# Gathering the adapter rows by eight small loads, and mixing the next batch item's matrix ahead of its updates

## What was changed

The B table is laid out by adapter in HBM. Instead of one load of all of it on SyncE's queue and GpSimd's copies, ScalarE reads the ids and issues eight loads, each with the adapter of one item (1 KB for each of 128 partitions), straight into `b_sb`. SyncE no longer waits for the copies before it loads item 1. In the loop, m's base part and the scores of item b+1 come before the second quarter of b's updates, and its expert part before the last; the Bx products of b+2 are all done by the end of iteration b. The scores go to the bank of Bx instead of that of m, so Bx of the next item waits for the exponentials, and m's base part no longer does.

```diff
-        b_all = xs[:, C * S:C * S + NA * C * R]
-        b_in = sem("b_in")
-        b_picked = sem("b_picked")
+        b_in = [sem(f"b_in{i}") for i in range(NB)]
...
             load_w(1)
-            sp.dma_start(b_all, b_tab.rearrange("p a m -> p (a m)")).then_inc(b_in, 16)
             load_x(0, 0)
...
             load_w(7)
-            sp.wait_ge(b_picked, NB)
             load_x(1, 0)
...
             def bx(b, q):
                 if q == 0:
-                    pe.wait_ge(b_picked, b + 1)
+                    pe.wait_ge(b_in[b], 16)
                     if b == 0:
                         pe.wait_ge(pad_set, 1)
                     else:
-                        pe.wait_ge(xr_done, b)
+                        pe.wait_ge(exp_done, b)
...
             def scores(b):
                 pe.wait_ge(wide_done, b + 1)
-                if b > 0:
-                    pe.wait_ge(m_copied, b)
-                nc.tensor.matmul(m_ps[:, 0:E], sum_wide[:, :], ka[:, b, :],
+                nc.tensor.matmul(bx_ps[:, 0:E], sum_wide[:, :], ka[:, b, :],
                                  start=True, stop=True).then_inc(scores_mm, 1)
...
-                    if first and j == 0:
-                        pe.wait_ge(exp_done, b + 1)
+                    if first and b > 0 and j == 0:
+                        pe.wait_ge(m_copied, b)
...
             for b in range(NB):
                 updates(b, 0)
-                if b + 1 < NB:
-                    bx(b + 1, 2)
-                    bx(b + 1, 3)
-                updates(b, 1)
+                if b == 0:
+                    bx(1, 2)
+                    bx(1, 3)
                 if b + 1 < NB:
                     add_quarters(b + 1)
+                    pick_m(b + 1, True, False)
+                    scores(b + 1)
+                updates(b, 1)
+                if b + 2 < NB:
+                    bx(b + 2, 0)
+                    bx(b + 2, 1)
                 updates(b, 2)
                 if b + 1 < NB:
-                    scores(b + 1)
-                if b + 2 < NB:
-                    bx(b + 2, 0)
-                updates(b, 3)
-                if b + 1 < NB:
-                    pick_m(b + 1, True, False)
                     for k in range(KE):
                         delta(b + 1, k, False, k == KE - 1)
+                updates(b, 3)
                 if b + 2 < NB:
-                    bx(b + 2, 1)
-
-        @block.gpsimd
...
+                    bx(b + 2, 2)
+                    bx(b + 2, 3)
...
+            _, adapter = nc.values_load_multi_w_load_instructions(
+                ids[0:1, 0:NB], engines=[mybir.EngineType.Activation], min_val=0, max_val=NA - 1)
+            for b in range(NB):
+                act.dma_start(b_sb[:, b, 0:C * R],
+                              b_tab[bass.ds(adapter[b], 1), :, :, :].rearrange("a p c r -> (a p) (c r)")
+                              ).then_inc(b_in[b], 16)
```

More of the change, by code:

```diff
@@ L21, in lora_ffn @@
     HQ = XP // XH
-    NA = b_tab.shape[1]
-    R = b_tab.shape[2] // C
+    NA, _, _, R = b_tab.shape
     HW = head.shape[1]
@@ L395, in exponentials @@
                 act.wait_ge(max_done, b + 1)
-                nc.scalar.activation(sexp[:, :], m_ps[:, 0:E], ACT.Exp, bias=neg_max[:, :],
+                nc.scalar.activation(sexp[:, :], bx_ps[:, 0:E], ACT.Exp, bias=neg_max[:, :],
                                      accum_out=ssum[:, :]).then_inc(exp_done, 1)
@@ L417, in _ @@
             copy_m(0)
[L418 to L422, removed]
+            quarters(1)
+            for b in range(NB):
+                if b + 1 < NB:
+                    x_rows(b + 1)
+                    exponentials(b + 1)
+                    copy_m(b + 1)
+                if b + 2 < NB:
+                    quarters(b + 2)
         @block.vector
@@ L427, in score_max @@
                 dve.wait_ge(scores_mm, b + 1)
-                nc.vector.tensor_reduce(neg_max[:, :], m_ps[:, 0:E], AX.X, ALU.max,
+                nc.vector.tensor_reduce(neg_max[:, :], bx_ps[:, 0:E], AX.X, ALU.max,
                                         negate=True).then_inc(max_done, 1)
@@ L472, in _ @@
             for b in range(NB):
-                for i in (0, 1):
+                add_update(b, 0, 0)
+                add_update(b, 0, 1)
+                if b + 1 < NB:
+                    score_max(b + 1)
+                add_update(b, 1, 0)
+                if b + 1 < NB:
+                    scale_g(b + 1)
+                add_update(b, 1, 1)
+                for i in (2, 3):
                     for h in range(2):
                         add_update(b, i, h)
[L476 to L483, removed]
 def kernel(**inputs):
@@ L525 @@
         "head": np.concatenate([a_rows, consts, id_bits], axis=1),
-        "b_tab": B.reshape(NA, R, C, P).transpose(3, 0, 2, 1).reshape(P, NA, C * R),
+        "b_tab": B.reshape(NA, R, C, P).transpose(0, 3, 2, 1),
         "w_gq": gq.reshape(C // 4, 4, P, -1).transpose(0, 2, 1, 3),
```

## The program it belongs to

```python
x: (8, 512, 2048) f32, ids: (8,) i32 in 3..7
# cond: a rank-16 LoRA pair chosen by the item's id (A, B: 8 adapters)
Bx  = einsum('bni,bri->bnr', x, B[ids])          # rank R = 16
c   = einsum('bnr,bor->bno', Bx, A[ids])
# ffn on c
base   = einsum('bsi,oi->bso', c, W_org)         # 2048 x 2048
q      = einsum('bi,ki->bk', c.mean(axis=1), Wq)
coeffs = softmax(einsum('bk,ek->be', q, lora_keys) / sqrt(128))   # 8 experts
h      = einsum('bsi,eir->bser', c, lora_down)
delta  = einsum('be,bser,ero->bso', coeffs, h, lora_up)
out    = x + base + delta
```

## Where the time went without the edit

| what | before |
|---|---|
| median of 3 runs | 230.82 us (230.81 to 231.42) |
| profiled execution, its own time | 230.82 us |
| its span | 229.0 us |
| PE busy | 204.7 us (89%) |
| DVE busy | 83.5 us (36%) |
| ACT busy | 24.8 us (11%) |
| POOL busy | 3.0 us (1%) |
| DMA | 95.65 MB, mean 418 GB/s |
| share of the SyncE queue's packets in 16 engines' span | 98.5% |
| chain that ended last | PE 57%, DMA 33%, DVE 5% |

### One profiled run, no edit

The page is one execution under the profiler, slowest core; times in us unless marked ns, Lnnn a source line. Parts: engine busy times, 40 slices in busy tenths (PEclk is TensorE's granted clock), DMA queues, the critical chain, the costliest instruction groups (busy, mean ns, idle before and its releaser), DMA issues.

```text
span 229.0 us, 2489 instructions
## 1 busy us (share of the span) xinstructions
PE 204.7 (89%) x1088; PEld 70.7 (31%) x1088; DVE 83.5 (36%) x105; ACT 24.8 (11%) x62; POOL 3.0 (1%) x12
## 2 busy tenths in 40 slices
PE   7699999999999999999999999988299879997910
PEld 3255554333444233232232322322012212232300
DVE  1000000000100000288494975935641933594930
ACT  2000110001200000220221202212101200221000
POOL 0000040000000000000000000000000000000000
PEclk9999999999999999999999999999859967999555
DMA  6999999999999999999999999999999999999995
GB/s 237 429 429 436 425 434 418 446 424 426 432 424 424 432 424 426 432 421 425 422 435 412 429 422 435 424 424 429 434 424 418 446 418 438 426 424 441 414 429 222
DMA packets 7498, 95.65 MB, mean 418 GB/s; under 512 B 832, under 2 KB 832, under 8 KB 832
## 3 DMA queue, kind: packets, MB, share of 16 engines
q1 hardware_dynamic: 7488, 95.51, 98.5%
HBM read 61.95 MB, written 33.55 MB: 417 GB/s over the span
## 4 chain that ended last, share of the span: by engine, by line
PE 57%; DMA 33%; DVE 5%; SPq 0%; issue 0%; ACT 0%
PE y_ps L226 25%; DMA out_y<-xs 23%; PE bx_ps L262 7%; PE y_ps L308 7%; PE m_ps L293 7%; DMA xs<-in_x 6%; PE y_ps L218 6%; DVE xs L448 5%; DMA xs<-in_w_gq 3%; PE m_ps L284 2%; PE y_ps L219 2%; PE bx_ps L269 1%; PE y_ps L238 0%; PE m_ps L275 0%; SPq L165 0%
## 5 line engine op out<-in xcount | busy, mean ns | idle before, releaser
L448 DVE TENSOR_TENSOR xs<-y_ps,xs 128x1024 f32<-128x1024 f32 x64 | 75.0, 1218 | 45.4 <-PE y_ps L308 45.3
L226 PE MATMUL y_ps<-xs,head_sb 128*128 128x512 f32 x128 | 57.6, 599 | 0.0
L308 PE MATMUL y_ps<-xr,m_sb 16*128 16x512 f32 x256 | 45.7, 704 | 1.2 <-ACT m_sb L401 0.7
L262 PE MATMUL bx_ps<-xs,b_sb 128*32 128x512 f32 x256 | 33.6, 623 | 8.8 <-DMA xs<-in_x 8.8
L226 PEld LDWEIGHTS y_ps<-xs,head_sb 128*128 128x128 f32 x128 | 23.5, 190 | 31.0 <-issue 30.9
L293 PE MATMUL m_ps<-up_sb,g_scaled 128*16 128x512 f32 x256 | 30.6, 610 | 0.0
L308 PEld LDWEIGHTS y_ps<-xr,m_sb 16*128 16x128 f32 x256 | 14.5, 198 | 30.7 <-DVE xs L448 12.4
L218 PE MATMUL y_ps<-xs,head_sb 128*128 128x512 f32 x32 | 16.5, 596 | 2.2 <-DMA xs<-in_w_gq 2.2
L262 PEld LDWEIGHTS bx_ps<-xs,b_sb 128*32 128x32 f32 x256 | 6.8, 110 | 26.4 <-issue 23.9
L293 PEld LDWEIGHTS m_ps<-up_sb,g_scaled 128*16 128x16 f32 x256 | 6.9, 100 | 23.3 <-issue 20.2
L471 DVE COPY p_sb<-y_ps 128x512 f32<-128x512 f32 x2 | 1.4, 692 | 30.2 <-PE y_ps L226 30.2
(11 more groups left out here) (33 smaller groups left out, 37.6 us busy)
## 6 DMA issues: line engine op xcount, KB each, us to landing
xs<-in_x SPq DMA_DIRECT2D x16, 2048.0 KB, 15.7
out_y<-xs SPq DMA_DIRECT2D x12, 2048.0 KB, 19.1
xs<-in_w_main SPq DMA_DIRECT2D x8, 2048.0 KB, 19.9
out_y<-xs SPq DMA_DIRECT2D x8, 1024.0 KB, 10.4
xs<-in_w_gq SPq DMA_DIRECT2D x4, 1280.0 KB, 11.8
up_sb<-in_up SPq DMA_DIRECT2D x2, 2048.0 KB, 25.1
head_sb<-in_head SPq DMA_DIRECT2D x1, 1104.5 KB, 5.3
xs<-in_b_tab SPq DMA_DIRECT2D x1, 1024.0 KB, 16.4
```

What stands on the lines that cost most here:

```text
L226: mm = nc.tensor.matmul(y_ps[:, j * S:(j + 1) * S], a_sb[:, n, :], w_ring[:, at, j * S:(j + 1) * S], start=(n == 0), stop=(n == C - 1))
L262: mm = nc.tensor.matmul(bx_ps[at:at + TILE, :], b_sb[:, b, c * R:c * R + TILE], chunks(b, c), start=(c < 4), stop=(c >= C - 4))
L308: mm = nc.tensor.matmul(y_ps[:, bank * S:(bank + 1) * S], m_sb[rows, b % 2, i * P:(i + 1) * P], xr[rows, b % 2, :], start=True, stop=True)
L448: nc.vector.tensor_tensor(at, y_ps[:, pair:pair + 2 * S], at, ALU.add).then_inc(y_added, 1)
```

## Forecast, written ahead of the run

The prediction took DMA transfers to bound the kernel from about 2 us to its end. Sum: 230.8 + 0.3 (small packets) + 0.3 (mean of a possible dry queue) - 0.1 (tail) = 231.3 us, range 230.2 to 233.2.

## Timing with the edit

The kernel now needs 1.3% more time.

The changed kernel takes 234.1 us (median of 6 runs, 232.96 to 237.15) against 230.9 us before (6 runs, 230.39 to 231.42). The ratio is 1.0126, 95% interval 1.0084 to 1.0168: slower by 1.3%, beyond the forecast range of 230.2 to 233.2 us. One of the six, 237.15 us, was an execution in the chip's slower state; the ratio leaves it out, and the other five, 232.96 to 235.02 us, have a median of 233.44 us. The profiled execution took 234.87 us and its span is 233.1 us (229.0 before), so it shows 4.1 us of difference, 0.9 us more than the medians do.

The account below looks back on a forecast made before the run.

Parts of the forecast that it names:

- The transfers bound the kernel throughout, and a better order shortens nothing: From about 2 us to the end: DMA share 1.00 to 1.01 at 423 to 427 GB/s, so TensorE's order only moves hidden waits.
- The time is lost where the queue runs dry, first at item 0's last quarter store: Only a queue running dry can cost time; the tightest place is the first item's four quarter stores, issued 99.85 to 108.53 us.
- The slack of 5.5 us is just used up by 5.3 us of moved work: First item's last quarter store: issue needed by 114 us; m's base part (0.98), expert part (3.43) and a Bx quarter (0.86) precede it.
- The eight loads may delay the first weights by up to 2.5 us: First stage: 1.05 MB at 427 GB/s ahead of the weights moves TensorE back by part of 2.5 us; DMA idles perhaps 0.5 to 2.
- Small packets add 0.3 us: The B table's loads: packets of 1 KB rather than 8 KB may add some tenths, entered as 0.3 us.
- The mean of a dry queue is 0.3 us: Allowance of 0.3 us in the sum for a transfer queue running dry, which may not come.
- The tail gives back up to 0.2 us, as stores are backed up there (0.1 in the sum): Kernel's end, where stores are already backed up: a gain of 0.2 us at most, entered as minus 0.1.

## Review

### Why the prediction was wrong

The main cause: the new order of TensorE's loop issues stores too late for a kernel that is bound by its transfers, and the DMA engines lose some microseconds that never come back, a part of them idle and a part of them busy at a lower rate. With the new order and the old loads the kernel took 233.66 us (ratio 1.0137, 1.009 to 1.0183); with the new loads and the old order 230.9 us (1.0008, 0.9994 to 1.0022); with both 234.1 us against 230.9 (1.0126, 1.0084 to 1.0168). The step that failed is the end of the loop, where the prediction saw a small gain and the new order leaves the engines without work.

- *The transfers bound the kernel throughout, and a better order shortens nothing.* Right in the main: 95.65 MB move in both, and no order tried was faster; the mean rate over the span fell from 418 to 410 GB/s.
- *The time is lost where the queue runs dry, first at item 0's last quarter store.* Right in kind and place for the profiled execution, but not in most of the amount. The store is issued at 116.7 us against 108.5, and the engines move 324 GB/s from 114 to 118 us at a share of 0.77. From 118 to 122 us they move 363 GB/s at a share of 1.03: that is no dry queue, and no run shows what it is.
- *The slack of 5.5 us is just used up by 5.3 us of moved work.* The sizes were right: the order's part came out at 5.5 us, and at 5.3 with the order alone. With the first stage at full clock that just fits: with the order alone, 114 to 118 us carried 440 GB/s.
- *The eight loads may delay the first weights by up to 2.5 us.* Wrong cause; that the size is near the 2.5 us is luck. The first weights' matmuls started at 9.03 us (9.18 before). The stage was late by 2.7 us because its first 6 us ran at a granted clock of 0.51, that is 1.2 GHz. The loads aren't needed for that, and did not bring it each time: with the new loads and the old order the stretch had 1.00, and a kernel with the old single load and a changed order had 0.72. With five warm-up matmuls in place of three, TensorE idled 1.43 us before those weights in place of 3.19, the stretch had 1.00, and the time was 232.61 us (1.007, 1.0042 to 1.0097).
- *Small packets add 0.3 us.* Not refuted. With the loads alone the ratio of 1.0008 allows -0.1 to +0.5 us, and while they were in flight (10 to 46 us) the engines moved 424 in place of 428 GB/s, which is 0.3 us of transfer. The Trainium skill, "DMA: Bandwidth & Descriptors", section "Specifications", puts the least size for full rate at 512 bytes; these are of 1 KB, and a rate within 1% of the old one agrees.
- *The mean of a dry queue is 0.3 us.* This term was mis-sized. The profiled execution lacks about 3.3 us of transfer in four stretches, 2.4 of them before 140 us; 1.9 of the 3.3 fall in the two stretches in which engines stood idle. The prediction looked at a single store, and not at the four half items behind it (items 1 and 2), which are issued 7.0, 8.3, 6.8 and 3.8 us later than before.
- *The tail gives back up to 0.2 us, as stores are backed up there (0.1 in the sum).* This is the step that failed in kind: the tail costs time. The newest half of x is now waited for ahead of all of item 6's updates, and item 7's expert part stands ahead of item 6's last ones. The additions that release item 6's second store end near 214.5 us with the order alone and at 207.3 before, and from 212 to 216 us the engines move 115 GB/s in place of 436, which lacks 2.9 us of transfer. (In the profile of the whole change, in which the first items' stores had already cost time, that stretch carries 332 GB/s and lacks 0.9 us.) With the old order put back for items 5 and 6 (and five warm-up matmuls) that stretch carries 422 GB/s; the kernel took 232.05 us (1.0054, 1.003 to 1.0079) against 232.61 with five warm-up matmuls alone, so what this repair is worth in time is not separated from the noise.

A thing that the prediction did not look at, and that the changed kernel itself largely avoids, is updates set side by side. In this kernel TensorE can lead VectorE by three pairs of PSUM banks only; a quarter of updates costs TensorE 1.07 us and VectorE 2.4. Four orders in which quarters of updates meet in the middle of the loop were slower than the kernel before by 1.9% to 2.9%. In the one that moved items 0 to 2's updates forward (235.46 us) the granted clock fell to 0.50 after the second such wait, and an item took 20.5 us in place of 14.1.

What stays open: how the loss divides between the early Bx products and the early parts of m (each tried alone makes updates meet, and costs more than both); how much the low clock of the first stage adds, since the intervals with three warm-up matmuls (1.0084 to 1.0168) and with five (1.0042 to 1.0097) overlap; and why the busy engines move less from 118 to 122 and from 132 to 136 us, which is a part of the 0.5% that remain with the end of the loop put right.

### What to carry to other kernels

In a kernel whose transfers never pause, judge an order of the compute engines by when each store can be issued, against the moment at which the queue ahead of it is empty; list that slack for each store, the last ones too, before work is moved ahead of them. Work that is made earlier makes other work later: here m was ready sooner, and the stores that feed the queue paid for it. And two groups that share a slow consumer (here VectorE's additions) want other TensorE work between them.

### What the runs showed of the hardware

- A short wait of TensorE was at times followed by a low clock for long. In the kernel with items 0 to 2's updates moved forward, a wait of 0.47 us between updates that VectorE paces (ended at 117.75 us) was followed by 10 us at a granted clock of 0.50 (120 to 130 us), though TensorE was busy for all 10. A wait of the same length that ended at 107.23 us was followed by full clock, so one such wait by itself does not bring the fall. The Trainium skill, "TensorE: Matmul & The Clock Gate", section "A second HAM failure mode: psum-queue depth-cycling", tells of a kernel whose short idles between groups of matmuls let the clock swing; this trace agrees with it, but for that first wait.
- The clock of the first weight stage isn't the same in each kernel with three warm-up matmuls: 1.00 in four profiles, 0.51 and twice 0.72 in three others (9 to 15 us). In those read with five it was 1.00.
- Eight loads of 128 KB on a second queue, issued from 7.1 us on among the large loads, left the start of the first matmuls where it was (9.03 us with the change, 9.28 with the loads alone, 9.18 before).
- Busy DMA engines don't always move at one rate. From 132 to 136 us of the changed kernel they moved 340 GB/s at a share of 0.96, where 80 to 100 us had 427 at 1.00.
